# Two small PSUM copies on ScalarE placed ahead of an exponential instead of behind it, in a fused two-layer decoder

## The edit

In slot 6, ScalarE's two copies of the weighted sums of the batch element before are issued ahead of the slot's exponential. Before, they were issued behind it. The instructions, their operands and the semaphores they wait for and raise are the same.

```diff
@@ -801,10 +801,10 @@
                                 copy_piece(layer, kind, j, 1 - h, here + i)
 
                         copy_pieces(True)
+                        if g == 6 and not (first and h == 0):
+                            copy_outs(b - 1, not first)
                         if not (first and k16 < LAG):
                             exponent(n - LAG, (k16 - LAG) % 16)
-                        if g == 6 and not (first and h == 0):
-                            copy_outs(b - 1, not first)
                         copy_pieces(False)
                         if g in (1, 5) and not (first and k16 < 3):
                             copy_rows(PAIR * b + (g - 3) // 2, (k16 - 3) % 16)
```

## What the kernel has to compute

```python
# layer 0; layer 1 is the same with the scale 1/sqrt(8)
q = (query @ Wq.T + bq).reshape(B, Lq, 16, 8).transpose(0, 2, 1, 3)    # B = 32, Lq = 56
k = (key @ Wk.T + bk).reshape(B, Lk, 16, 8).transpose(0, 2, 1, 3)      # Lk = 1500
v = (value @ Wv.T + bv).reshape(B, Lk, 16, 8).transpose(0, 2, 1, 3)
energy = jnp.einsum('bhqd,bhkd->bhqk', q, k) / jnp.sqrt(jnp.float32(E))
attn = jax.nn.softmax(energy, axis=-1)
out = jnp.einsum('bhqk,bhkd->bhqd', attn, v)
out = out.transpose(0, 2, 1, 3).reshape(B, Lq, E)
return out @ Wo.T + bo
```

## Baseline

| | value |
|---|---|
| time, median of 3 runs | 2054.68 us (2050.52 to 2056.46) |
| profiled execution, its own time | 2061.53 us |
| its span in the profile | 2059.7 us |
| mean granted TensorE clock | 0.954 |
| TensorE matmuls busy | 1883.6 us (91%) |
| VectorE busy | 1324.9 us (64%) |
| ScalarE busy | 1120.6 us (54%) |
| GpSimd busy | 879.3 us (43%) |
| share of the chain that ended last: TensorE, ScalarE | 82%, 4% |
| L774 (`outs` copies) on that chain | 2% |

### Its profile

How to read it: one execution, slowest core, us unless ns; L and a number is a source line. 1 busy time by engine, 2 the same in 40 slices (tenths; PEclk the granted TensorE clock), 3 DMA queues, 4 the chain that set the end, 5 groups by cost and what they waited for, 6 DMA issues and landing times.

```text
span 2059.7 us, 60613 instructions
## 1 busy us (share of the span) xinstructions
PE 1883.6 (91%) x23936; PEld 1370.1 (67%) x23936; DVE 1324.9 (64%) x2536; ACT 1120.6 (54%) x1457; POOL 879.3 (43%) x355
## 2 busy tenths in 40 slices
PE   6967899999999999997898777999999999999988
PEld 4735677777777777774343545777777777777773
DVE  4654677777777777773233545777777777777752
ACT  2125566666666666652233234666666666666652
POOL 4154455555555555520000452555555555555500
PEclk8888999999999999997899978999999999999999
DMA  2046666666666666640000056666666666666610
GB/s 80 0 89 114 124 135 126 125 128 126 127 127 137 126 121 133 124 103 1 0 0 30 11 110 125 123 127 131 132 129 123 130 125 127 129 135 127 120 35 18
DMA packets 78519, 207.75 MB, mean 101 GB/s; under 512 B 34424, under 2 KB 37376, under 8 KB 72064
## 3 DMA queue, kind: packets, MB, share of 16 engines
q1 hardware_dynamic: 78464, 206.97, 50.2%
HBM read 54.35 MB, written 0.92 MB: 27 GB/s over the span
## 4 chain that ended last, share of the span: by engine, by line
PE 82%; issue 5%; ACT 4%; SPq 3%; DVE 3%; POOL 1%; DMA 1%; ACTq 0%; POOLq 0%; DVEq 0%; PEldq 0%
PE ps L481 17%; PE pw L499 16%; PE ps L468 15%; PE pw L444 8%; PE pw L448 7%; PE pw L626 3%; PE ps L638 3%; PE pw L491 2%; ACT outs L774 2%; PE pw L509 1%; SPq L277 1%; SPq L308 1%; PE ps L375 1%; DVE pT L886 1%; ACT pT L757 1%
## 5 line engine op out<-in xcount | busy, mean ns | idle before, releaser
L976 DVE TENSOR_REDUCE bankmax<-ps 112x1 f32<-112x1000 f32 (+1 forms) x1024 | 914.0, 934 | 432.7 <-PE ps L468 389.2
L757 ACT ACTIVATE pT<-ps 125x1344 f32<-125x1344 f32 x512 | 660.9, 1291 | 398.1 <-PE ps L481 383.3
L481 PEld LDWEIGHTS ps<-qstack,kstack 99*125 99x125 bf16 x6144 | 433.0, 139 | 161.3 <-ACT pT L757 76.1
L468 PE MATMUL ps<-kstack,qstack 96*112 96x500 bf16 x1536 | 429.8, 388 | 34.4 <-DVE bankmax L976 34.4
L481 PE MATMUL ps<-qstack,kstack 99*125 99x112 bf16 x6144 | 445.5, 223 | 11.8 <-ACT pT L757 11.5
L499 PE MATMUL pw<-pT,v 125*32 125x112 f32 x12288 | 355.3, 265 | 2.8 <-ACT pT L757 2.8
L499 PEld LDWEIGHTS pw<-pT,v 125*32 125x32 f32 x12288 | 293.0, 111 | 21.5 <-ACT pT L757 3.0
L1123 POOL TENSOR_TENSOR qstack<-qall,w_mask 96x896 bf16<-96x896 f32 (+1 forms) x64 | 107.3, 1676 | 449.6 <-PE ps L481 432.4
L1136 POOL TENSOR_TENSOR kroom<-kT,w_zero 128x1500 bf16<-128x1500 f32 x64 | 171.9, 2686 | 269.9 <-DMA kstack<-kroom 240.9
L468 PEld LDWEIGHTS ps<-kstack,qstack 96*112 96x112 bf16 x1536 | 168.7, 131 | 128.7 <-DVE bankmax L976 51.1
L448 PE MATMUL pw<-w_c_wv,ctx_room 128*125 128x128 f32 x1536 | 218.5, 286 | 5.0 <-ACT v L742 3.6
(11 more groups left out here) (164 smaller groups left out, 1332.2 us busy)
## 6 DMA issues: line engine op xcount, KB each, us to landing
kstack<-kroom SPq DMA_DIRECT2D x1536, 46.9 KB, 3.0
ctx_room<-ctxT_dram SPq DMA_DIRECT2D x64, 750.0 KB, 5.7
kstack<-kstack SPq DMA_DIRECT2D x128, 375.0 KB, 3.8
kstack<-kstack SPq DMA_DIRECT2D x128, 187.5 KB, 3.7
qall<-cT SPq DMA_DIRECT2D x48, 42.0 KB, 2.9
qall<-qall SPq DMA_DIRECT2D x6, 336.0 KB, 9.7
kroom<-m_w_dram SPq DMA_DIRECT2D x1, 1024.0 KB
ctx_room<-m_w_dram SPq DMA_DIRECT2D x1, 1024.0 KB
```

The source lines that it names most:

```text
L468: r = mm(scores[0:UW, j, :KCW], qstack[h][0:SR, g, :, :], kstack[0:SR, h, g, j * KCW:(j + 1) * KCW], start=True, stop=True)
L481: r = mm(turned_scores[0:KW, kt // TPC, kt % TPC * UW:(kt % TPC + 1) * UW], kstack[:, h, g, kt * KW:(kt + 1) * KW], qstack[h][:, g, :, :], ...
L757: nc.scalar.activation(pT[:, :, g * UW:(g + 1) * UW].rearrange("p (j t) q -> p j t q", j=KC), turned_scores[0:KW, :, :TPC * UW].rearrange( ...
L976: V.tensor_reduce(bankmax[:, k16:k16 + 1, j], scores[0:UW, 2 * j:2 + j, :KCW], AX.XY, ALU.max).then_inc(S["max_done"], 1)
```

## Forecast, written ahead of the run

The prediction took TensorE to bound the kernel in the cross-attention stages. Saving 0.47 us in each of 62 places gives 29 us, and 2054.7 - 29 gives 2026 us, with a range of 2018 to 2038 us.

## Timing with the edit

New time over old: 0.9836, so faster.

| | before | changed |
|---|---|---|
| time, median of 4 runs | 2055.57 us | 2021.99 us |
| lowest and highest | 2050.52, 2057.09 | 2017.27, 2030.92 |
| ratio, 95% interval | | 0.9836 (0.9811 to 0.9861) |
| span of the profiled execution | 2059.7 us | 2015.4 us |
| mean granted TensorE clock in it | 0.954 | 0.961 |

The ratio is 1.64% less time, 33.7 us of 2055.57, with an interval of 28.6 to 38.9 us. The forecast of 2026 us was 4 us off. The kernel before has one run more here than when the forecast was made, and its median moved by 0.9 us with it.

The account below looks back on a forecast made before the run.

Parts of the forecast that it names:

- TensorE is the bound and loses 0.49 us per element to outs: Cross-attention, slots 6 to 7: turn_max waits for the outs copies, a 0.49 us hole, 29.6 us in 62 places.
- ScalarE's gap holds the copies: Slot 6: 0.6 us of copies fit ScalarE's 1.12 us idle before the exponential, ending near 611.3; the exponential keeps its start.
- The next condition is the v copy, so 0.47 us count and not 0.49: Slot 7: the V piece behind turn_max needs the v copy, so starts near 613.67 instead of 614.14; 0.47 us saved.
- Nothing else catches the gain: VectorE, GpSimd and context loads have slack and move along with TensorE; slots next waiting on DMA or maxima could return part.
- The slower rival, a lower clock once the holes are gone: TensorE's mean granted clock 0.93 instead of 0.954: some 43 us more, about 2068 us; chance of slower 0.03.

## Review

### Why the prediction was right

The main cause of the measured 33.6 us: in slot 6 of each batch element the two outs copies, 0.6 us on ScalarE, stood behind the exponential, where two things that TensorE needed next waited for them. These were `turn_max`, two small matmuls for which TensorE waits until the copies have read the PSUM bank that both use, and the V piece (the projection of values in slot 7), which needs its bank emptied by the v copy, ScalarE's next instruction behind outs. The change moved the outs copies ahead of the exponential, into 1.12 us in which ScalarE had been idle. TensorE's V piece of slot 7 came 0.77 us behind the score before it and comes 0.28 us behind it now; 0.49 us in 62 places (32 batch elements in each of two layers, less the first of each) is 30 us, inside the measured 28.6 to 38.9 us (ratio 0.9836, 0.9811 to 0.9861). The 4 us between 30 and 33.6 are not explained and lie within the noise of the runs.

**TensorE is the bound and loses 0.49 us per element to outs.** Right. With the wait of `turn_max` for outs, 29.6 us in 62 places, gone from the trace, 28 batch elements at a granted clock of 1.00 took 656.6 us where they had taken 670.6: 0.50 us each, so the hole came back in full. The wait itself is a guard of the PSUM bank: in the program `turn_max` writes other columns of the bank that the outs copies read. The Trainium skill (PSUM — Partial Sum Buffer, section PSUM bank collisions raise a hardware error) states that accesses of two engines must be kept apart by bank and quadrant (32 partitions) and not by address. By that rule such a wait can't just be dropped; no run here tried it.

**ScalarE's gap holds the copies.** Right. The exponential behind them kept its distance to the one before (2.84 us, then 2.85), and the idle time in front of it went from 1.12 to 0.50 us. With the copies made twice ahead of the exponential, 1.1 us of them, that distance was still 2.85 us and the time was 0.9851 of before against 0.9836; made twice behind it, the kernel got 25 us slower. The same instructions cost 25 us at one place and nothing measurable at the other.

**The next condition is the v copy, so 0.47 us count and not 0.49.** Right in kind: the chain of waits after the change runs exponential, v copy, V piece. It was also needed to get the size right. With `turn_max` moved behind the V piece, so that it waited for nothing, but the outs copies and the v copy in their old order, TensorE waited 0.78 us for the v copy in the same place and the kernel got 9.5 us slower. With the v copy ahead of outs and TensorE's order as before, the wait for outs doubled to 0.98 us and the kernel got 24 us slower. Only with both relieved was there a gain: with `turn_max` behind the V piece and the v copy ahead of the outs copies, which stayed behind the exponential, the kernel got 16.7 us faster. The change relieves both at once. The estimate of 0.47 us came out as 0.48 to 0.50 us; over 62 elements that miss is 1 to 2 us.

**Nothing else catches the gain.** Right. The idle time in front of VectorE's maxima in slot 0 shrank from 1.92 to 1.43 us and GpSimd's wait for TensorE ahead of its query spread from 432.4 to 399.9 us in all: both still wait for TensorE, neither became the bound. TensorE's matmuls waited 3.7 us for context loads before and 4.7 after, 1 us more, so the loads gave back next to nothing of the gain.

**The slower rival, a lower clock once the holes are gone.** It did not occur. The granted clock was 1.00 in the batch elements in both traces, though matmuls were busy in 653.8 of 656.6 us after (99.6%) against 656.1 of 670.6 before (97.8%), and the mean was 0.961 against 0.954. The difference lies outside these 28 elements: 0.82 against 0.85 ahead of it, 0.84 against 0.88 at the end of layer 0. Why it was granted differently there is not settled by these runs. It goes with the profiled pair's 44.3 us, where the mechanism gives 30; another execution of the changed kernel, at a mean clock of 0.955, spanned 2029.1 us, 30.6 us under the 2059.7 of before at 0.954.

### What to carry to other kernels

Where the bounding engine waits for an engine that is half idle, look at the order of that engine's instructions: a short one placed behind a long one whose input comes late can go into the gap ahead of it, if its own input is already there (here the input was complete at 610.24 us and the gap ended at 611.83). Before pricing it, follow all that stood behind the moved instruction, not only the wait that the profile names: here the V piece's wait for the v copy stood behind the named one, hardly shorter in what it could give back (0.47 us against 0.49), and each of the two kernels that relieved only one of them was slower than before. The gain is the smaller of the two savings, and the idle time left in the gap says how much more can be put there for nothing.

### What the runs showed of the hardware

In these traces, instructions of ScalarE that follow each other without a wait overlap at their ends. A pair of 128x112 copies shows 0.59 to 0.61 us in the records, but the next instruction starts 0.47 to 0.49 us behind the pair's start, and before the change the first outs copy started 0.10 us before the exponential's recorded end (613.02 against 611.83 + 1.29 = 613.12). So the added work cost about the spacing of starts: with the outs copies made twice behind the exponential, TensorE's wait grew by 0.49 us per element, and not by the recorded 0.59. The Trainium skill (ScalarE: Activation LUTs, section What ACT_TABLE_LOAD costs) states that back-to-back ACTIVATEs overlap by about 93 ns; the trace agrees, with 0.10 us between the exponential and the first outs copy, both ACTIVATE.
